# Node attention with the sources on the partitions, and a second table of edge counts

**Profiler page.** How to read it: one execution, slowest core, us unless ns; L and a number is a source line. 1 busy time by engine, 2 the same in 40 slices (tenths; PEclk the granted TensorE clock), 3 DMA queues, 4 the chain that set the end, 5 groups by cost and what they waited for, 6 DMA issues and landing times. The chain is left out here.

```text
span 6077.3 us, 88662 instructions
## 1 busy us (share of the span) xinstructions
PE 4612.8 (76%) x24482; PEld 3877.4 (64%) x24483; DVE 2716.6 (45%) x5068; ACT 2116.1 (35%) x3279; POOL 789.0 (13%) x769
## 2 busy tenths in 40 slices
PE   2466665888884749966949979979849959969666
PEld 1455554555553539844838868868739959959644
DVE  4243446777775340032148959859741130020233
ACT  2222221454442310142426646656624320030232
POOL 2545551000000510001200000000012210000000
PEclk8677777999996879978979989989959979989878
DMA  2322321111111333202211101111022123313100
GB/s 88 87 78 76 90 78 32 74 73 75 75 74 53 100 107 151 79 28 76 92 49 57 56 31 59 45 42 59 33 78 66 64 77 143 128 70 152 52 16 23
DMA packets 149925, 438.51 MB, mean 72 GB/s; under 512 B 25352, under 2 KB 89565, under 8 KB 133436
## 3 DMA queue, kind: packets, MB, share of 16 engines
q1 hardware_dynamic: 114972, 341.23, 15.7%
q0 software_dynamic: 34848, 96.08, 5.6%
HBM read 340.98 MB, written 96.25 MB: 72 GB/s over the span
## 5 line engine op out<-in xcount | busy, mean ns | idle before, releaser
L2351 PE MATMUL p_acc<-p_H,p_eT 125*125 125x256 f32 x3750 | 823.8, 379 | 0.0
L2351 PEld LDWEIGHTS p_acc<-p_H,p_eT 125*125 125x125 f32 x3750 | 695.6, 187 | 106.1
L646 PE MATMUL p_acc<-p_heavy,H 125*128 125x200 f32 x3200 | 545.9, 334 | 21.7 <-DMA p_heavy<-edge_sums 21.7
L646 PEld LDWEIGHTS p_acc<-p_heavy,H 125*128 125x128 f32 x3200 | 545.3, 191 | 22.5 <-issue 22.5
L965 POOL DMA_INDIRECT p_message<-edge_table,p_index x425 | 456.4, 1074 | 364.0 <-PE p_acc L1178 242.0
L1919 DVE TENSOR_REDUCE p_mean<-F 128x1 f32<-128x3125 f32 x10 | 34.0, 3403 | 974.0 <-PEq L83 974.0
L1178 PE MATMUL p_acc<-p_message,p_spread 125*125 125x260 f32 x1666 | 425.1, 422 | 29.1 <-issue 29.1
L1635 ACT ACTIVATE p_hid<-p_up,p_b1s 128x125 f32<-128x125 f32 x764 | 270.7, 365 | 413.1 <-PE p_up L1611 345.2
L1611 PE MATMUL p_up<-p_xT,p_w1s 128*128 128x125 f32 x3056 | 385.9, 284 | 33.7 <-issue 11.4
L1611 PEld LDWEIGHTS p_up<-p_xT,p_w1s 128*128 128x128 f32 x3056 | 376.4, 199 | 54.8 <-issue 35.1
L1178 PEld LDWEIGHTS p_acc<-p_message,p_spread 125*125 125x125 f32 x1666 | 348.0, 211 | 98.5 <-issue 31.1
(11 more groups left out here) (433 smaller groups left out, 7343.8 us busy)
## 6 DMA issues: line engine op xcount, KB each, us to landing
p_heavy<-edge_sums SPq DMA_DIRECT2D x96, 1250.0 KB, 7.9
p_count<-edge_counts SPq DMA_DIRECT2D x75, 762.9 KB
edge_sums<-p_sums SPq DMA_DIRECT2D x32, 1250.0 KB, 4.4
edge_counts<-p_total SPq DMA_DIRECT2D x32, 610.4 KB
p_w1s<-in_L_ffn_W SPq DMA_DIRECT2D x17, 1024.0 KB
p_got<-made SPq DMA_DIRECT2D x25, 560.0 KB
p_dst_all<-dst_row SPq DMA_DIRECT2D x25, 531.2 KB
p_w2s<-in_L_ffn_Wd SPq DMA_DIRECT2D x8, 1024.0 KB
```

Source lines behind the costliest of these rows:

```text
L646: last = pe.matmul(acc[:, m, h, 0:2 * GD], M[:, t, h * 128:(h + 1) * 128], heavy[0:P, 2 * m:2 * m + 2, t], start=(t == 0), stop=(t == T - 1))
L2351: last = pe.matmul(acc[:, s, 0:C], eT[:, r % 4, a % 4], H[:, a, 0:C], start=(a == 0), stop=(a == T - 1))
```

**Starting point.**

| what | value |
|---|---|
| median of 3 runs | 6065.96 us (6057.42 to 6066.81) |
| profiled execution: its own time | 6078.96 us |
| profiled execution: span | 6077.3 us |
| PE busy | 4612.8 us (76%) |
| DVE busy | 2716.6 us (45%) |
| ACT busy | 2116.1 us (35%) |
| POOL busy | 789.0 us (13%) |
| mean granted TensorE clock | 0.868 of full speed |
| in 3700 to 3900 us (inside the second attention layer), of 200.00 us: PE, DVE, ACT busy | 200.00, 184.01, 132.69 us |

**Task.**

```python
# graph: 3125 nodes, 53125 edges (src, dst), self loops among them; layer 2 of the network uses it as:
def gat_conv(x, src, dst, W, a_src, a_dst, b):
    h = x @ W
    s = h @ a_src
    d = h @ a_dst
    alpha = jax.nn.leaky_relu(s[src] + d[dst], NEG_SLOPE)      # NEG_SLOPE = 0.2
    n = h.shape[0]
    m = jax.ops.segment_max(alpha, dst, num_segments=n)
    ex = jnp.exp(alpha - m[dst])
    denom = jax.ops.segment_sum(ex, dst, num_segments=n)
    w = ex / (denom[dst] + 1e-16)
    out = jax.ops.segment_sum(h[src] * w[:, None], dst, num_segments=n)
    return out + b
...
    x = x / norms
    ...
    x = jax.nn.gelu(gat_conv(x, src, dst, W1, as1, ad1, b1), approximate=False)
    x = jax.nn.gelu(gat_conv(x, src, dst, W2, as2, ad2, b2), approximate=False)
    x = jax.nn.gelu(gat_conv(x, src, dst, W3, as3, ad3, b3), approximate=False)
```

**Patch.**

`count_edges` stores two tables. The first keeps one row for each destination but holds the penalty itself, 1e30 where there is no edge and 0 where there is one, in bf16; ScalarE makes it while it copies the turned group out of PSUM. The second holds the counts as they are, with the sources on the rows; GpSimd copies them to 16-bit integers and a DMA writes them in rows of 100 counts.

`attend_nodes` now works in 5 groups of 625 destinations, each in 25 units of 125 sources by 625 destinations, with the sources on the partitions. The maxima are still taken with the destinations on the partitions, from the stored penalty: five tiles before the loop, the other 20 within it, in units 3, 7, 11, 15 and 18 of the first four groups. The shifts that follow from them are spread over all partitions by products of ones with diagonal matrices. For each unit ScalarE adds the source term to one spread shift (`low`), VectorE does the leaky step, ScalarE bounds it at 1 (`bounds`) and takes the exponential (`exponents`), and VectorE multiplies by the counts. A unit goes to TensorE as it is, as the stationary operand of five products. A column of ones beside the features gives the denominators in the same products. The units lie in six slots.

```diff
-        total = ph.sb("total", [GD, N], U16)
+        total = ph.sb("total", [GD, N], BF16)
+        big = ph.sb("big", [GD, 1])
+        whole = ph.sb("whole", [128, T, GD], U16)
...
+            pool.memset(whole[:], 0.0).then_inc(whole_ready, 1)
+            pool.sem_inc(whole_stored, 16)
+            pool.wait_ge(whole_ready, 1)
+            with pool.Fori(0, GROUPS) as j:
+                pool.wait_ge(block_kept, j * TB + (TB + 2))
+                pool.wait_ge(whole_stored, j * 16 + 16)
+                pool.nop(nofuse=True)
+                pool.tensor_copy(whole[0:P], turned[:]).then_inc(whole_ready, 1)
...
+                act.wait_ge(whole_ready, j + 1)
...
-                    act.activation(total[:, a * P:e * P], flip[:, f % 4, 0:(e - a) * P], ACT.Copy).then_inc(flip_kept, 1)
+                    act.activation(total[:, a * P:e * P], flip[:, f % 4, 0:(e - a) * P], ACT.Relu, scale=-BIG, bias=big[:, 0:1]).then_inc(flip_kept, 1)
...
-                    sp.dma_start(counts[bass.ds(j * GD, GD), :], total[:]).then_inc(stored, 16)
+                    sp.dma_start(absent[bass.ds(j * GD, GD), :], total[:]).then_inc(stored, 16)
+                    sp.wait_ge(whole_ready, j + 2)
+                    sp.nop(nofuse=True)
+                    sp.dma_start(turned_counts[:, bass.ds(j * GD, GD)].rearrange("(h n) d -> n h d", n=128), whole[:]).then_inc(whole_stored, 16)
...
+SLOTS_E = 6
+PASSES = (3, 7, 11, 15, 18)
...
+            def tile_pen(t):
+                if t < T:
+                    if t >= 2:
+                        sp.wait_ge(masked, t - 1)
+                    split_rows(sp, pen[:, t % 2], absent[nodes(t), :], pen_loaded[t % 2])
+            def unit_count(v):
+                if v < UNITS:
+                    if v >= SLOTS_E:
+                        sp.wait_ge(weighed, v - SLOTS_E + 1)
+                    q, a = divmod(v, T)
+                    sp.dma_start(count[:, v % SLOTS_E], turned_counts[a * 128:(a + 1) * 128, q * GN:(q + 1) * GN]).then_inc(count_loaded[v % SLOTS_E], 16)
+            tile_pen(0)
+            tile_pen(1)
+            for v in range(SLOTS_E):
+                unit_count(v)
+            for t in range(GT):
+                tile_pen(t + 2)
+            for q in range(NG):
+                for u in range(T):
+                    unit_count(q * T + u + SLOTS_E)
+                    if u in PASSES:
+                        tile_pen((q + 1) * GT + PASSES.index(u) + 2)
...
+            def highest(t):
+                dve.wait_ge(pen_loaded[t % 2], (t // 2 + 1) * 32)
+                dve.wait_ge(masked, t)
                 dve.nop(nofuse=True)
+                dve.tensor_tensor_reduce(out=reached[:], in0=S[:], in1=pen[:, t % 2], scale=1.0, scalar=0.0, op0=ALU.subtract,
+                                         op1=ALU.max, accum_out=peak[:, t:t + 1]).then_inc(masked, 1)
+            def shifts(q):
+                p, d = peak[:, q * GT:(q + 1) * GT], d_col[:, q * GT:(q + 1) * GT]
+                dve.wait_ge(masked, (q + 1) * GT)
+                then(dve.tensor_tensor(p, p, d, ALU.add))
+                then(dve.scalar_tensor_tensor(out=p, in0=p, scalar=0.2, in1=p, op0=ALU.mult, op1=ALU.max))
+                then(dve.tensor_tensor(both[:, :, 0], d, p, ALU.subtract))
+                then(dve.scalar_tensor_tensor(out=both[:, :, 1], in0=d, scalar=0.2, in1=p, op0=ALU.mult, op1=ALU.subtract))
+                if q:
+                    dve.wait_ge(shift_done, q)
+                dve.nop(nofuse=True)
+                dve.tensor_tensor(diag.rearrange("p k h n -> p (k h) n"), g.ident[0:P, 0:P].unsqueeze(1).to_broadcast([P, 2 * GT, P]),
+                                  both[:].rearrange("p k a -> p (k a)").unsqueeze(2).to_broadcast([P, 2 * GT, P]), ALU.mult).then_inc(diag_ready, 1)
+            def leaky(q, u):
+                v = q * T + u
+                dve.wait_ge(low_ready, v + 1)
+                o = e[0:P, v % SLOTS_E]
+                dve.scalar_tensor_tensor(out=o, in0=shift[:, q % 2, 0], scalar=s_col[:, u:u + 1], in1=o, op0=ALU.add, op1=ALU.max).then_inc(leaky_ready, 1)
+            def weigh(q, u):
+                v = q * T + u
+                k = v % SLOTS_E
+                dve.wait_ge(raised, v + 1)
+                dve.wait_ge(count_loaded[k], (v // SLOTS_E + 1) * 16)
+                dve.nop(nofuse=True)
+                dve.tensor_tensor(e[0:P, k], e[0:P, k], count[0:P, k], ALU.mult).then_inc(weighed, 1)
+            def end(q):
+                dve.wait_ge(unit_used, (q + 1) * T)
+                then(dve.tensor_scalar(den[:], acc[:, :, C:C + 1].rearrange("p k a -> p (k a)"), 1e-16, None, ALU.add))
+                then(dve.reciprocal(den[:], den[:]))
+                for k in range(GT):
+                    dve.scalar_tensor_tensor(out=out[:, q * GT + k], in0=acc[:, k, 0:C], scalar=den[:, k:k + 1],
+                                             in1=b_all[:], op0=ALU.mult, op1=ALU.add).then_inc(acc_free, 1)
+            for i in range(NG):
+                feed(i)
+                if i == 0:
+                    dve.wait_ge(s_kept, len(SPANS))
+                highest(i)
+            dve.wait_ge(h_kept, T + GT)
+            then(dve.tensor_copy(s_col[:], H[:, :, C]))
+            then(dve.tensor_scalar(s_low[:], s_col[:], 0.2, None, ALU.mult))
+            then(dve.tensor_copy(d_col[:], H[:, :, C + 1]))
+            dve.memset(H[:, :, C:C + 1], 1.0).then_inc(columns_ready, 1)
+            shifts(0)
+            for q in range(NG):
+                for u in range(T):
+                    leaky(q, u)
+                    if u == 1 and q:
+                        end(q - 1)
+                    if u:
+                        weigh(q, u - 1)
+                    if u in PASSES and q < NG - 1:
+                        highest((q + 1) * GT + PASSES.index(u))
+                    if u == PASSES[-1] + 1 and q < NG - 1:
+                        shifts(q + 1)
+                weigh(q, T - 1)
+            end(NG - 1)
...
+            def keep_shift(q):
+                act.wait_ge(shift_done, q + 1)
+                for j in range(3):
+                    n = min(2, GT - 2 * j)
+                    act.activation(shift[:, q % 2, :, 2 * j * P:(2 * j + n) * P].rearrange("p a (t n) -> p a t n", t=n),
+                                   spread[:, j, 0:n * 2 * P].rearrange("p (t a n) -> p a t n", t=n, a=2), ACT.Copy).then_inc(shift_kept, 1)
+                act.wait_ge(shift_kept, 3 * (q + 1))
+            def low(q, u):
+                v = q * T + u
+                if v >= SLOTS_E:
+                    act.wait_ge(unit_used, v - SLOTS_E + 1)
+                act.activation(e[0:P, v % SLOTS_E], shift[:, q % 2, 1], ACT.Identity, bias=s_low[:, u:u + 1]).then_inc(low_ready, 1)
+            def bounds(q, u):
+                v = q * T + u
+                o = e[0:P, v % SLOTS_E]
+                act.wait_ge(leaky_ready, v + 1)
+                act.activation(o, o, ACT.Relu, scale=-1.0, bias=g.ones[0:P, 0:1]).then_inc(bounded, 1)
+            def exponents(q, u):
+                v = q * T + u
+                o = e[0:P, v % SLOTS_E]
+                act.wait_ge(bounded, v + 1)
+                act.activation(o, o, ACT.Exp, scale=-1.0, bias=g.ones[0:P, 0:1]).then_inc(raised, 1)
+            keep_shift(0)
+            low(0, 0)
+            low(0, 1)
+            for q in range(NG):
+                for u in range(T):
+                    bounds(q, u)
+                    if u < T - 2:
+                        low(q, u + 2)
+                    elif q < NG - 1:
+                        low(q + 1, u + 2 - T)
+                    exponents(q, u)
+                    if u == T - 3 and q < NG - 1:
+                        keep_shift(q + 1)
...
+            pe.wait_ge(columns_ready, 1)
+            def spreads(q):
+                pe.wait_ge(diag_ready, q + 1)
+                if q:
+                    pe.wait_ge(shift_kept, 3 * q)
+                for k in range(GT):
+                    last = pe.matmul(spread[:, k // 2, k % 2 * 2 * P:(k % 2 + 1) * 2 * P], g.ones[0:P, 0:P], diag[:, k].rearrange("p a n -> p (a n)"),
+                                     start=True, stop=True)
+                last.then_inc(shift_done, 1)
+            spreads(0)
+            for q in range(NG):
+                if q:
+                    pe.wait_ge(acc_free, q * GT)
+                for u in range(T):
+                    v = q * T + u
+                    if u == PASSES[-1] + 1 and q < NG - 1:
+                        spreads(q + 1)
+                    pe.wait_ge(weighed, v + 1)
+                    for k in range(GT):
+                        last = pe.matmul(acc[:, k, 0:C + 1], e[0:P, v % SLOTS_E, k * P:(k + 1) * P], H[:, u, 0:C + 1], start=(u == 0), stop=(u == T - 1))
+                    last.then_inc(unit_used, 1)
```

More of the change, by code:

```diff
@@ L663, with count_edges @@
 ROWS = 128
-def count_edges(nc, g, counts, weights):
+def count_edges(nc, g, absent, turned_counts, weights):
     with Phase(nc) as ph:
@@ L704, in count_edges @@
```

(171 more changed lines are left out.)

**Outcome.** New time over old: 1.013, so slower.

The changed kernel takes 6139.06 us (median of 9 runs, 6112.21 to 6161.97) against 6061.69 us for the kernel before (median of 10): a ratio of 1.013 (95% interval 1.0104 to 1.0156), 77 us slower. The profiled execution took 6124.92 us; with it and one more, of 6170.3 us, the median stays the same. Its span is only 46 us above that of before, because the edge attention ahead of the counting, which the change does not touch, ended 40 us earlier in it. That stretch varies: it was 980.5 to 1008.3 us in three more profiles with the new attention, and 1016.1 in one more with the old.

What follows compares the result with a forecast made beforehand. The prediction took TensorE to pace the old attention layers, and ScalarE, waiting for VectorE's leaky step behind the maxima, to slow the new ones. Three layers +75 us and counting +20 us led to 6160 us, range 6030 to 6320.

Steps and rivals of the forecast that it cites:

- 25 us more a layer: Node-attention layers: loop and end 17 us longer, setup about 8 us longer; +75 us for the three layers.
- The group of 25 units: Attention loop, a group with maxima: 50 us of units, 16 us of ScalarE waits, about 8 us of group change: 74 us.
- the forecast's own terms: At each in-loop maximum, ScalarE waits 0.8 + 3.4 + 0.8 us against its own 2.0, losing about 3.2 us.
- A ScalarE pass: Attention loop: one ScalarE pass over 625 columns estimated at 0.65 us, three passes making 2.0 us a unit.
- The change of groups: Attention loop, between groups: five results of 484 ns each, the diagonals and the copies of the shifts, about 8 us.
- The last group: Attention loop, last group of a layer, without maxima: runs at TensorE's pace, 55 us.
- The loop with its end: Each attention layer: four groups, a last group and 5 us at the end make 356 us, 17 more than before.
- The setup: Start of each attention layer, before the loop: five maxima and a longer first chain add about 8 us.
- Counting: Counting stage: a GpSimd copy and 102,400 packets of 200 bytes, mostly hidden behind other work, add 20 us.
- The strongest other side: Attention loop: six slots carry TensorE across the maxima, a layer about 300 us, time near 5970 us; faster given 0.22.

**Why the prediction was right.**

The prediction was 6160 us (range 6030 to 6320) and slower; 6139.06 us was measured, 77 us above the kernel before where 94 were forecast. The main cause is the place of the in-loop maxima in VectorE's order, together with a ScalarE that has no slack. With the leaky step moved one unit ahead of the maximum, and no work left out, an attention layer fell from 442.7 to 403.6 us (425.6 before the change) and the whole kernel to 6021.33 us, 0.995 of before (0.9925 to 0.9974). The second cause is GpSimd's cast for the new table: added alone to the kernel before, it and its store made the counting 21.7 us longer and the kernel 1.0035 times as long (1.0009 to 1.006).

The mechanism of the layers was forecast as it came. That the total came so near is partly luck: the forecast had 25 us more a layer, the first two measured 17.1 more, and 8 us elsewhere were in no term.

- *The group of 25 units, forecast 74 us, took 74.80.* Each maximum was to stop ScalarE for 3.2 us and did for 2.97; the forecast's own terms, 0.8 + 3.4 + 0.8 us less 2.0, make 3.0. A ScalarE pass was mis-sized, at 0.65 us from activations of another shape: one record is 0.80 us, and passes follow each other every 0.706, so a unit takes 2.12 us and not 2.0. The change of groups, forecast 8 us, was left with 6.9. These errors nearly cancel (five waits 14.9 instead of 16 us, 25 units 53 instead of 50), which is luck. The Trainium skill (ScalarE: Activation LUTs, What ACT_TABLE_LOAD costs) puts an activation with a pointer bias at 280 ns + 0.833 ns a column, by estimate 801 ns for 625, and lets successive ones overlap by 93 ns; the trace agrees, with 802 and 706 ns.
- *The last group, without maxima, at TensorE's pace: forecast 55 us, measured 56.1* (3921.91 to 3978.02).
- *The loop with its end, forecast 17 us longer a layer, was 18.6 longer.* TensorE's stretch from the first instruction of the loop to its last product took 355.6 us in the second layer against 341.4 before, 14.2 more, and as much more in the first. From there to the next layer's first instruction on VectorE it took 31.4 and 29.8 us against 26.4 and 26.0, 4.4 more on average.
- *The setup, forecast 8 us longer a layer for five maxima and a longer first chain, was not longer.* From a layer's first instruction on VectorE to the first of the loop on TensorE it took 56.3, 56.3 and 55.6 us in the three layers, against 56.4, 59.2 and 59.2 before. The five maxima of 3.41 us run beside the projection: in the second layer the last of them ends at 3606.21 us, TensorE's projection at 3606.33. This term is the one most at fault: 24 us of the forecast, where the three layers show 7 us less than before.
- *Counting, forecast +20 us for the cast and the small packets together, got 22 us longer*, but the reason given, packets mostly hidden, was not the mechanism, so this size was right by luck. While GpSimd casts, a VectorE instruction of 0.25 us takes 2.27. With the cast cut to 100 of 2500 columns and every store kept, no such instruction was over 0.27 us, and the kernel was within its uncertainty of before (1.0014, 0.9984 to 1.0044). The Trainium skill (SBUF — State Buffer, Who interferes with whom) says that GpSimd and some VectorE instructions lock a shared pair of ports for a whole instruction, and the later one waits. The traces agree: the cast began first, and the held instruction ended with it (1513.06 and 1513.00 us in the changed kernel).
- *The strongest other side, that the six slots would carry TensorE across the maxima and give 5970 us, did not happen.* For the slots to help, ScalarE would have had to get ahead between maxima: it needs 2.12 us a unit and TensorE 2.2, so a wait of 2.97 every fourth unit left both at 11.56 us for four units. Where ScalarE was given slack, by leaving out one of its three passes, a group fell to 64.61 us although the waits at the maxima stayed (3.14 to 3.40 us).

The 8 us that no term held lie between the counting's last copy and the first attention layer. The last store of the new table lands 8.2 us after its issue there, but it makes little of them: in the kernel before with the new table alone, where that store landed after 11.9 us, this stretch was only 2.3 us longer than before. The cause of the rest stays open.

**What to carry to other kernels.**

When a long instruction is slipped into an in-order engine that feeds another step by step, look at which step stands right behind it: put the one that the next engine waits for ahead of it, and the same work can turn from a loss into a gain (1.013 to 0.995 here). By these runs a buffer of several slots hides such a stop only if the engine that fills it is clearly faster than the one that empties it; compare their times per unit before counting on it. And work given to an idle GpSimd need not be free for VectorE: look for VectorE instructions beside it that got longer.

**What the runs showed that was not expected.**

A cast of 2500 columns on GpSimd, 2.27 to 3.64 us, held one small VectorE instruction for up to 2.30 us instead of sharing with it. The times suggest that the cast had been held first. In the changed kernel, and with the second table alone, a cast that ran beside VectorE ended 2.12 to 2.16 us after VectorE's two-operand product `p_heavy` had ended, however early it had begun, and with 100 columns 0.12 to 0.14 us after. Casts with no VectorE work beside them took 2.27 and 0.27 us. So the spread of the cast's length looks like a wait for that product; no run tried this by itself. Three casts, of the second table alone, of the changed kernel and of the short cast (start us, duration us):

```profile
1518.44 1.33 DVE L760 TENSOR_TENSOR p_heavy<-p_low,p_part  x1
1518.82 3.09 POOL L721 CAST p_whole<-p_turned 125x2500 uint16<-125x2500 f32 x1 [22.83 <-ACT p_sums L853]
1519.68 2.27 DVE L766 TENSOR_SCALAR p_low_more<-node_number,p_lo 125x125 int16 x1
```

```profile
1509.56 1.32 DVE L762 TENSOR_TENSOR p_heavy<-p_low,p_part  x1
1510.61 2.39 POOL L722 CAST p_whole<-p_turned 125x2500 uint16<-125x2500 f32 x1 [24.07 <-ACT p_sums L855]
1510.80 2.26 DVE L768 TENSOR_SCALAR p_low_more<-node_number,p_lo 125x125 int16 x1
```

```profile
1515.53 1.33 DVE L760 TENSOR_TENSOR p_heavy<-p_low,p_part  x1
1516.50 0.48 POOL L721 CAST p_whole<-p_turned 125x100 uint16<-125x100 f32 x1 [25.68 <-ACT p_sums L853]
1516.77 0.27 DVE L766 TENSOR_SCALAR p_low_more<-node_number,p_lo 125x125 int16 x1
```

The stored rows of 200 bytes, 102,400 of them, cost the counting nothing that could be measured. With the full cast TensorE's records in the counting stage, 3395 as before, were also busy for longer: 712.4 us at a mean granted clock of 0.93 of full speed with the table alone, and 706.6 us at 0.94 in the changed kernel, against 697.1 us at 0.95 before. Whether the cast's stops lower the clock was not tried by itself.
